# Phase A of a vision tower: another order of TensorE's work on scores, state sums, attention sums and the transposed output

### Which function is being tuned?

```python
h = tokens @ W.T + b                                   # 768 pixels -> 192
h = h + attn(layernorm(h))
# attn(x):
latent = silu(rmsnorm(x) @ w_comp)                     # 192 -> 128
q, k, v = split(latent @ w_qkv);  q, k = elu(rope(rmsnorm(q))) + 1, elu(rope(rmsnorm(k))) + 1
kv_states = cumsum(k v^T * gate * dt / df) * df;  z_states = cumsum(k * dt / df) * df
out = (q . kv_states) / clip(q . z_states, 1e-5)       # 12 heads of 16
x = x + (rmsnorm(out) @ w_proj) * silu(latent @ w_outgate)
xn = rmsnorm(x);  return x + (silu(xn @ w1) * (xn @ w2)) @ w3     # 192 -> 512 -> 192
```

### What does the change do?

Four things move on TensorE, and two follow on the other engines. The scores of a chunk go with `g` outside and `j` inside, so that consecutive matmuls use different row groups, and all four banks are released near the end. The state sums come ahead of the second chunk's scores. The first chunk's attention sums come right after those scores, ahead of the second `project`, and go to bank 0 (the second chunk's go to bank 1, and wait for the state sums to have been read). The first `by_token` comes ahead of the second gate-and-up, and half of the fourth gate-and-up comes ahead of the transposes of `o`. ScalarE copies the first sums between its reads of the two projections; VectorE does the second gating step before the division into `o`.

```diff
-        sums_p = [bank[1][:, 0:HG * FC], bank[0][:, 0:HG * FC]]
+        sums_p = [bank[0][:, 0:HG * FC], bank[1][:, 0:HG * FC]]
...
+            def gate_up_half(j, part):
+                for k in range(KT):
+                    last = pe.matmul(gu_p[j % 2][:, part * N2:(part + 1) * N2],
+                                     w_gu[:, k, part, j * 128:(j + 1) * 128], xf_t[:, k, :],
+                                     start=(k == 0), stop=(k == KT - 1))
+                return last
...
             def all_scores(n, p, c):
-                for j in range(4):
-                    if c:
-                        pe.wait_ge(st_masked, (n - 1) * 8 + j + 1)
-                    for g in range(HG):
+                for g in range(HG):
+                    for j in range(4):
+                        if c and g == 0:
+                            pe.wait_ge(st_masked, (n - 1) * 8 + j + 1)
                         r = slice(32 * j, 32 * j + DH)
                         last = pe.matmul(bank[4 + j][:, g * FC:(g + 1) * FC],
                                          qk_t[r, p, c, 1, g, :], qk_t[r, p, c, 0, g, :], start=True, stop=True)
-                    last.then_inc(st_done, 1)
+                        if g == HG - 1:
+                            last.then_inc(st_done, 1)
...
                 if s2:
-                    all_scores(*s2, 1)
                     n, p = s2
                     pe.wait_ge(vf_ready, n)
...
                     last.then_inc(kv_done, 1)
+                    all_scores(n, p, 1)
+                    reuse(pe, state_ready, n, 1)
+                    if s0:
+                        pe.wait_ge(h_ready, s0[0])
+                    attend(n, p, 0)
                 if s1:
                     if s2:
                         pe.wait_ge(st_masked, (s2[0] - 1) * 8 + 6)
                     project(1)
-                if s2:
-                    n, p = s2
-                    pe.wait_ge(kv_masked, n)
-                    reuse(pe, state_ready, n, 1)
-                    attend(n, p, 0)
...
                     pe.wait_ge(st_masked, n * 8)
+                    pe.wait_ge(kv_masked, n)
                     pe.wait_ge(state_ready, n)
-                    if s0:
-                        pe.wait_ge(h_ready, s0[0])
                     attend(n, p, 1)
+                    by_token(n, 0)
                 if s3:
                     gate_up(s3[0], 1)
                 if s2:
-                    by_token(s2[0], 0)
                     by_token(s2[0], 1).then_inc(pv_done, 1)
                 if s3:
                     n, p = s3
                     pe.wait_ge(gated_ready, (n - 1) * GJ + 1)
                     gate_up(n, 2)
+                if s3:
+                    n, p = s3
+                    pe.wait_ge(gated_ready, (n - 1) * GJ + 2)
+                    gate_up_half(3, 0)
                 if s2:
                     n, p = s2
                     pe.wait_ge(o_ready, n)
                     transpose4(xt_p, o).then_inc(ot_done, 1)
                 if s3:
-                    n, p = s3
-                    pe.wait_ge(gated_ready, (n - 1) * GJ + 2)
-                    gate_up(n, 3)
+                    gate_up_half(3, 1).then_inc(gu_done, 1)
...
                         nc.scalar.copy(v_raw[:, c].rearrange("p h e -> p (h e)"), vg_p[c][:, 0:D])\
                             .then_inc(act_read, 1)
-                if s2:
+                        if s2 and c == 0:
+                            copy_sums(s2[0], 0)
+                if s2 and not s1:
                     copy_sums(s2[0], 0)
...
+                if s3:
+                    gated_ffn(s3[0], 1)
                 if s2:
...
                     last.then_inc(o_ready, 1)
-                if s3:
-                    gated_ffn(s3[0], 1)
```

More of the change, by code:

```diff
@@ L474, in transpose4 @@
                 return last
-            def gate_up(n, j):
[L477 to L482, removed]
+            def gate_up_half(j, part):
[4 more added lines that the diff above has]
+                return last
+            def gate_up(n, j):
+                gate_up_half(j, 0)
+                gate_up_half(j, 1).then_inc(gu_done, 1)
             def all_scores(n, p, c):
-                for j in range(4):
-                    if c:
-                        pe.wait_ge(st_masked, (n - 1) * 8 + j + 1)
-                    for g in range(HG):
+                for g in range(HG):
+                    for j in range(4):
+                        if c and g == 0:
+                            pe.wait_ge(st_masked, (n - 1) * 8 + j + 1)
                         r = slice(32 * j, 32 * j + DH)
```

### What does the profiler show before the change?

One profiled execution on the slowest core, in us unless ns is written; L12 is line 12 of the kernel. 1 busy time (PEld: TensorE's weight loads), 2 busy tenths in 40 slices (PEclk: granted clock), 3 DMA queues, 4 the chain that ended last, 5 costly groups with the idle time before them and its releaser, 6 DMA issues. The chain is left out here.

```text
span 3624.7 us, 84806 instructions
## 1 busy us (share of the span) xinstructions
PE 3095.3 (85%) x28268; PEld 2601.4 (72%) x28268; DVE 2563.1 (71%) x7157; ACT 1337.0 (37%) x3352; POOL 1537.9 (42%) x3695
## 2 busy tenths in 40 slices
PE   4999999999999999994899999799999999924444
PEld 3788888888888788874566666589999999813333
DVE  4778777887777766664777777666666666566666
ACT  1343344433434334440222222234444334335554
POOL 3555555555555555550555555411111111123333
PEclk9999999999999999997999999999999999956667
DMA  3111111111111111101011111111111111122221
GB/s 84 39 35 35 37 40 40 35 34 37 40 40 33 37 37 40 40 12 26 27 33 30 33 30 33 39 36 36 36 36 37 36 37 36 30 83 68 68 68 57
DMA packets 252925, 146.05 MB, mean 40 GB/s; under 512 B 140740, under 2 KB 241732, under 8 KB 252772
## 3 DMA queue, kind: packets, MB, share of 16 engines
q1 hardware_dynamic: 252868, 145.34, 15.3%
HBM read 100.16 MB, written 38.67 MB: 38 GB/s over the span
## 5 line engine op out<-in xcount | busy, mean ns | idle before, releaser
L479 PE MATMUL bank<-a_xf_t,a_w_gu 96*128 96x256 f32 x1568 | 378.8, 385 | 7.1 <-ACT a_xf_t L762 0.7
L479 PEld LDWEIGHTS bank<-a_xf_t,a_w_gu 96*128 96x128 f32 x1568 | 284.6, 191 | 51.2 <-DVE a_gated L957 18.5
L1776 POOL TENSOR_TENSOR c_r<-c_mv,c_eps 128x1 f32<-128x1 f32 x98 | 18.5, 189 | 657.7 <-DVE c_mv L1799 657.7
L1280 PE MATMUL bank<-b_w,b_y_t 96*128 96x384 f32 x784 | 287.8, 489 | 1.7 <-ACT b_y_t L1340 1.7
L1321 ACT ACTIVATE b_gelu<-b_z 128x384 f32<-128x384 f32 x196 | 102.4, 523 | 448.6 <-DVE b_z L1447 448.6
L533 PE MATMUL bank<-a_w_tok,a_pixels 128*128 128x192 f32 x1176 | 206.0, 333 | 35.1 <-DVE keep L943 33.9
L1995 PE MATMUL bank<-d_ident,d_xq 112*96 112x112 bf16 x224 | 27.4, 304 | 238.1 <-DVE d_xq L2125 238.1
L533 PEld LDWEIGHTS bank<-a_w_tok,a_pixels 128*128 128x128 f32 x1176 | 194.8, 194 | 40.1 <-DVE keep L943 33.9
L1003 DVE TENSOR_TENSOR a_scores<-bank,a_mask 128x384 f32<-128x384 f32 x392 | 190.5, 547 | 41.9 <-PE bank L491 41.7
L1311 PE MATMUL bank<-b_w,b_g_t 128*128 128x192 f32 x1176 | 209.4, 328 | 0.7 <-ACT b_g_t L1332 0.7
L491 PEld LDWEIGHTS bank<-a_qk_t 16*128 16x128 f32 x2352 | 171.2, 187 | 44.4 <-DVE a_scores L1003 25.6
(11 more groups left out here) (316 smaller groups left out, 8717.0 us busy)
## 6 DMA issues: line engine op xcount, KB each, us to landing
residual<-a_h_new SPq DMA_DIRECT2D x49, 192.0 KB, 2.1
b_h_in<-residual SPq DMA_DIRECT2D x98, 96.0 KB, 1.9
residual<-b_h_new SPq DMA_DIRECT2D x98, 96.0 KB, 1.7
c_h_in<-residual SPq DMA_DIRECT2D x196, 48.0 KB, 2.1
c_h_res<-residual SPq DMA_DIRECT2D x196, 48.0 KB, 2.0
residual<-c_h_new SPq DMA_DIRECT2D x196, 48.0 KB, 1.9
d_h_in<-residual SPq DMA_DIRECT2D x28, 336.0 KB, 3.8
d_h_again<-residual SPq DMA_DIRECT2D x28, 336.0 KB, 3.6
```

The source lines that it names most:

```text
L479: last = pe.matmul(gu_p[j % 2][:, part * N2:(part + 1) * N2], w_gu[:, k, part, j * 128:(j + 1) * 128], xf_t[:, k, :], start=(k == 0), stop ...
L1280: last = pe.matmul(up_p[half], y_t[:, p, k, :], w1[:, k, half * HALF:(half + 1) * HALF], start=(k == 0), stop=(k == KT - 1))
```

### How fast was the old version?

| what | value |
|---|---|
| time, median of 3 runs | 3629.0 us (3627.82 to 3629.06) |
| profiled execution: its own time, and its span | 3626.49 us, 3624.7 us |
| busy over the span: TensorE matmul, VectorE, GpSimd, ScalarE | 85%, 71%, 42%, 37% |
| 600 to 1200 us (inside phase A): TensorE matmul, VectorE busy | 580.13 us, 476.55 us of 600 |
| granted TensorE clock, 600 to 1200 us | 0.99 of full |
| in one step: `project` of one chunk, two matmuls' records | 0.99 us and 0.81 us |
| in one step: state sums (`kv_p`), 12 records | 1.55 us |
| in one step: `gate_up` of one `j`, 8 records | 1.89 us |

### What happened to the run time?

Change in run time: +2.0%.

The changed kernel took 3700.95 us (median of 4 runs, 3698.05 to 3703.59) against 3628.41 us before: 1.0201 times as long, 95% interval 1.0183 to 1.0219, or 72.5 us more. The profiled execution took 3700.66 us, its span is 3698.9 us.

The account below looks back on a forecast made before the run. The prediction took each phase A step as a loop of TensorE and VectorE up to o; moves cancel, second masks come net up to 0.5 us later, so about 0.3 us for 47 steps gives 14 us more: 3643 us, range 3600 to 3680.

Parts of the forecast that it names:

- over 1 us of TensorE per step, but off the loop: Phase A: closer-running scores free over 1 us of TensorE per step, which does not shorten the TensorE-VectorE loop.
- These cancel: Phase A loop: half gate-and-up takes about 0.9 us out of TensorE's part, gating step adds about 0.85 us to VectorE's.
- The scores' pace: A chunk's 24 score records: estimated 1.3 us, between 1.92 us before and the attention sums' 0.86 us.
- the 0.5 us a step that the prediction counted here as a loss: Second masks 1.1 us later, 0.53 us wait for state sums gone: net 0.5 us later, nothing if records overlap like attention sums.
- the step is a loop of TensorE and VectorE: Phase A: TensorE from o's transposes to scores 13.8 us, VectorE's masks and state ending 8.4 us later, then 9.9 us until o.
- small terms that add up to 14 us: Phase A: cancelling moves and later second masks, taken as about 0.3 us for each of 47 steps, 14 us more.
- The forecast's case in which the scores don't overlap better: Scores in phase A: the step grows by over 1 us, to 3690 us; held less likely, no separate chance given.

### Why was the prediction wrong?

The prediction said slower, 3643 us in a range of 3600 to 3680; measured were 3701 us, 72.5 us more than before where 14 us had been forecast. The direction was right, most of the amount was not, and the main cause, TensorE's slow clock in each step, was not in it; so that the direction came out was in the main luck.

**The main cause, which was missing: TensorE's clock.** The sum counted every matmul at full clock. In the changed kernel, the scores take 2 us less of TensorE in a step and the state sums (1.45 us) stand ahead of the second scores, so TensorE comes 1.6 us too early to the third gate-and-up, whose PSUM bank VectorE's first gating step still reads. About 1.5 us behind the end of that wait the granted clock falls from 1.00 to 0.50, stays there for some 7 us in every step, and is 0.90 on average from 300 to 1100 us against 0.99 before. When that wait was filled with seven matmuls whose results nobody needs (the filler below), the clock was 1.00 and the time 3645 us, 56 us less than the changed kernel's 3701 us: that much of the loss is the slow clock. The prediction saw the freed time ("over 1 us of TensorE per step, but off the loop") and took it to cost nothing. It cost 56 us, 1.2 us a step: on the slow clock, TensorE's work behind the wait grew until TensorE, and no longer VectorE, was last to come to `o`'s transposes (`o` ready at 912.83, transposes from 913.60).

**"These cancel": the step that failed in the sum itself.** The second gating step, moved ahead of `o`, was to add 0.85 us to VectorE's part of the loop and the half gate-and-up to take 0.9 us from TensorE's. Both moves took place, but they did not cancel: once VectorE has `o` behind it, its next gating step needs the third tanh, and ScalarE makes that only after copying the transposed `o`. The gating step that had filled this time was gone, so VectorE waits 0.70 us there and TensorE 0.55 us for the features that come out of it. With these two moves (the end of the change) put onto the kernel before with quick scores, the time went from 3602 to 3635 us; with them taken out of the changed kernel whose wait is filled, it went from 3645 to 3615 us. So at full clock they cost 30 to 33 us, about 0.65 us a step, not nothing. Taken out of the changed kernel as it is, with the clock still at 0.91, they gave back only 14 us (3701 to 3687 us).

**The scores' pace was mis-sized.** 1.3 us was estimated for 24 records from two rows, 1.92 us in one row group after another and 0.86 us for sums round the column groups. They took 0.95 us, and the state sums 1.4 us where 1.6 us had been counted. With both, the second masks started 4.8 us behind the first scores and not 5.5, and the state was there 8.2 us behind them and not 8.9, so the 0.5 us a step that the prediction counted here as a loss was a gain of 0.2 us. The Trainium skill's page "TensorEngine Tiling (Array Packing)", section "Tiling Modes", says that different tiles can load weights and multiply in parallel. The traces agree: the same 24 records take 0.95 us when neighbours use different row groups, and 1.92 us when matmuls in a row use the same one.

**What was right, and what was luck.** That the step is a loop of TensorE and VectorE with VectorE's list up to `o` in it fits the kernel before and the runs with quick scores that leave out the end of the change and keep the clock up (3602 us, and 3615 us with the filler), where TensorE waits 1.02 us for `o`; with the end in, the waits are for ScalarE's tanh and for the features behind it. The changed kernel with the filler took 3645 us at full clock, next to the forecast of 3643 us, but that is luck: where the forecast had small terms that add up to 14 us, the parts were -29, +12 and +30 us. The forecast's case in which the scores don't overlap better gave 3690 us; with the old order of the scores in the changed kernel it was 3709 us. And the quick scores do help the loop where they stand in the old sequence: alone they took the kernel from 3631 to 3602 us. That was the best of all that was measured, and the forecast had no case in which one part is good and the others undo it. One account, against the 3631 us that the kernel before took beside these runs, goes from one measured kernel to the next: quick scores -29, the middle (state sums and attention sums early, with the filler in it) about +12, the end (gating ahead of `o`, half gate-and-up) about +30, the slow clock +56, together about +70. Taken in another order the parts get other shares: without the end, the filler was worth 72 us and not 56.

**The parts depend on each other.** With the old order of the scores put back into the changed kernel, the clock was back at 0.99 and the time still 3709 us, since the second scores then came 2.0 us late for VectorE in each step. The quick scores save 1.2 us a step in this sequence at full clock; but with them the wait ahead of the third gate-and-up is 1.60 us and the clock falls, and without them it is 0.77 us and the clock stays.

### What carries over to other kernels?

Time freed on a busy TensorE need not be harmless idle time: look where it will gather, and whether it becomes one longer wait in every step (1.60 us here; a single wait of 1.02 us a step left the clock at 0.99). If the granted clock in slices of a step shows 0.50 behind such a wait, fill the wait with work, first with matmuls without a use to learn what the clock is worth, then with real work moved there (which no run here tried). And when an operation is moved to the other side of a wait, look for what it had been hiding: moved ahead of `o`, the gating step laid bare a chain over ScalarE that it had covered.

### What did the runs show of the hardware?

- In the changed kernel, a wait of 1.60 us once in a step was followed by the half clock, in the step shown beginning about 1.5 us after the wait had ended and lasting some 7 us in which TensorE was nearly always busy (5.70 of 6.00 us, with a second wait of 0.30 us in it). With only the quick scores put into the kernel before, one wait of 1.02 us a step left the clock at 0.99. With the old order of the scores put back into the changed kernel, waits of 0.77, 0.65 and 0.55 us lay in 9 us of a step, 2.0 us together, and the clock stayed at 0.99. So the sum of idle time in a step did not decide it.
- A wait is not the whole story: the kernel before has a granted clock of 0.50 from 1413.5 to 1416.5 us, with no wait of TensorE in the profile ahead of it. Its cause stays open.
- Float32 matmuls on 16 rows that go round the four row groups take 40 ns a record (24 in 0.95 us), against 80 ns one group after the other, and near the 36 ns of the sums that go round the column groups (24 in 0.86 us).
